# Attention over half units: the turn of the negated maxima, the turn of the old outputs and the first value products moved to other steps

## The diff under test

TensorE turns the negated maxima at the end of step s = 2 (the third) instead of s = 5, and waits ahead of it for an older normalisation; ScalarE copies them in s = 3 instead of s = 6. The old outputs are turned at the end of s = 4 instead of s = 3, and normalised after the 22nd maximum of the half unit instead of the 18th. The first part of the first values of a half unit moves from the end of s = 1 to the middle of s = 2; the second part of the last values of the half unit before moves from the end of s = 0 to the middle of s = 1; ScalarE's copy of the old sums comes one exponential later.

```diff
--- before.py
+++ after.py
@@ -691,9 +691,9 @@
                             act.wait_ge(scores, b * Z * NB + z * NB + n + 1)
                             act.activation(probs[:, step % PSLOTS, h, :], psum[:, S_BANK + n % S_RING, :],
                                            ACT.Exp).then_inc(exp_done, 1)
-                            if h == 1 and s == 1 and b * Z + z >= 1:
+                            if h == 2 and s == 1 and b * Z + z >= 1:
                                 copy_out(b * Z + z - 1)
-                            if h == 1 and s == 6 and (z + 1 < Z or not last):
+                            if h == 1 and s == 3 and (z + 1 < Z or not last):
                                 copy_max(b, z + 1)
                             if (z, s, h) == (2, 4, 1):
                                 gap_power(0, b)
@@ -960,23 +960,23 @@
                                       ring[rows, g, 0, h % HH, half * QH:(half + 1) * QH], start=True, stop=True).then_inc(scores, 1)
                             if ahead:
                                 max_block(b, y, n, False)
-                            if h == 1 and s != 1 and step >= 2:
+                            if h == 1 and s == 2:
+                                values(step - 2, 0)
+                            if h == 1 and step >= 2:
                                 values(step - 2, 1)
-                        if step:
+                        if step and s != 1:
                             values(step - 1, 0)
-                        if step and s == 0:
-                            values(step - 1, 1)
-                        if (z, s) == (4, 3):
+                        if (z, s) == (4, 2):
                             pe.wait_ge(ranks_copied[0], b + 1)
-                        if s == 5 and (z + 1 < Z or not last):
-                            if b * Z + z:
-                                pe.wait_ge(norm_done, b * Z + z)
+                        if s == 2 and (z + 1 < Z or not last):
+                            if b * Z + z > 1:
+                                pe.wait_ge(norm_done, b * Z + z - 1)
                             turn_max(b, z + 1)
                         if (z, s) == (3, 7):
-                            pe.wait_ge(nm_copied, b * Z + z + 2)
+                            pe.wait_ge(norm_done, b * Z + z)
                             rank(0, b, AUX_BANK)
-                        if b * Z + z and s == 3:
-                            turn_out(b * Z + z - 1, b * Z + z + 1)
+                        if b * Z + z and s == 4:
+                            turn_out(b * Z + z - 1, min(b * Z + z + 2, B * Z))
 
             for b in range(B):
                 attention(b, b == B - 1)
@@ -1450,7 +1450,7 @@
                             maximum(b, y, j)
                         if j == 2 and (z + 1 < Z or not last):
                             whole_maximum(b, z + 1)
-                        if b * Z + z and j == 4 * GH + 1:
+                        if b * Z + z and j == 5 * GH + 1:
                             normalise(b * Z + z - 1)
                         route_step(b, z, j, route)
```

## The computation

```python
xn = _layernorm(x, axis=-1)
q, k, v = (xn @ W.T + b, split into 16 heads of 8)
scores = jnp.einsum('bqhd,bkhd->bhqk', q * HEAD_DIM ** -0.5, k)
probs = jax.nn.softmax(scores, axis=-1)
out = jnp.einsum('bhqk,bkhd->bqhd', probs, v).reshape(b, s, d)
x = x + out @ Wo.T + bo + moe(xn)
```

## The kernel as it stood

| | before |
|---|---|
| median of 3 runs | 1351.59 us (1348.33 to 1354.19) |
| the profiled execution | 1349.52 us, span 1347.7 us |
| PE (TensorE) busy | 1175.9 us, 87% |
| DVE (VectorE) busy | 906.6 us, 67% |
| ACT (ScalarE) busy | 839.7 us, 62% |
| POOL (GpSimd) busy | 348.0 us, 26% |
| mean granted TensorE clock | 0.933 |

### Its profile

How to read it: one execution, slowest core, us unless ns; L and a number is a source line. 1 busy time by engine, 2 the same in 40 slices (tenths; PEclk the granted TensorE clock), 3 DMA queues, 4 the chain that set the end, 5 groups by cost and what they waited for, 6 DMA issues and landing times.

```text
span 1347.7 us, 27077 instructions
## 1 busy us (share of the span) xinstructions
PE 1175.9 (87%) x9393; PEld 564.5 (42%) x9393; DVE 906.6 (67%) x2086; ACT 839.7 (62%) x1530; POOL 348.0 (26%) x628
## 2 busy tenths in 40 slices
PE   3788899888898988999889989899889999999990
PEld 2521222222222222222222221477767777777770
DVE  4788989999999998989998970135634345444111
ACT  2513777788777887868877876434556646466440
POOL 4430010211210302112103023040451755633404
PEclk9865989999999998979998997899989999999995
DMA  9330000100100101001000040244321222322312
GB/s 318 137 124 25 12 16 27 33 16 20 42 26 2 41 27 35 12 23 42 26 3 17 2 135 25 71 128 120 115 64 52 86 69 72 99 70 61 94 33 70
DMA packets 84859, 80.37 MB, mean 60 GB/s; under 512 B 10590, under 2 KB 70294, under 8 KB 84729
## 3 DMA queue, kind: packets, MB, share of 16 engines
q1 hardware_dynamic: 75004, 61.42, 15.1%
q0 software_dynamic: 8192, 16.79, 4.2%
q10 hardware_dynamic: 1536, 0.43, 0.2%
HBM read 42.53 MB, written 35.69 MB: 58 GB/s over the span
## 4 chain that ended last, share of the span: by engine, by line
PE 55%; DVE 17%; ACT 9%; issue 6%; DMA 5%; SPq 5%; POOL 3%; POOLq 0%; ACTq 0%; DVEq 0%
PE psum L925 13%; DVE mpart L1399 12%; PE psum L959 11%; PE psum L1113 5%; PE psum L1091 5%; SPq L396 4%; PE psum L898 3%; DMA ring<-nmT 3%; ACT probs L692 3%; PE psum L1104 3%; PE psum L1010 3%; PE psum L1146 2%; POOL v_all L571 2%; PE psum L938 1%; PE psum L1164 1%
## 5 line engine op out<-in xcount | busy, mean ns | idle before, releaser
L1399 DVE TENSOR_REDUCE mpart<-psum 128x1 f32<-128x512 f32 x1024 | 631.0, 682 | 51.5 <-PE psum L898 49.1
L692 ACT ACTIVATE probs<-psum 128x512 f32<-128x512 f32 x1024 | 552.3, 596 | 169.2 <-PE psum L959 162.6
L898 PE MATMUL psum<-ring 51*128 51x512 bf16 x1024 | 361.2, 408 | 25.9 <-DVE mpart L1399 17.8
L959 PE MATMUL psum<-ring 51*128 51x512 bf16 x1024 | 327.4, 398 | 34.1 <-DMA ring<-nmT 26.2
L925 PE MATMUL psum<-probs,v_all 128*9 128x256 f32 x4096 | 328.1, 400 | 18.4 <-ACT oT L680 18.4
L504 POOL TENSOR_TENSOR pool_pause<-ident 128x1 f32<-128x1 f32 x172 | 35.0, 204 | 644.3 <-DVE mx L1406 591.4
L707 ACT ACTIVATE probs<-psum 128x512 f32<-128x512 f32 x168 | 98.0, 595 | 136.3 <-PE psum L1104 82.0
L571 POOL DMA_INDIRECT v_all<-outs_dram,row_of x128 | 124.2, 970 | 190.1 <-DMA outs_dram<-probs 146.6
L959 PEld LDWEIGHTS psum<-ring 51*128 51x128 bf16 x1024 | 66.1, 94 | 249.3 <-ACT probs L692 193.3
L925 PEld LDWEIGHTS psum<-probs,v_all 128*9 128x9 f32 x4096 | 66.1, 89 | 182.2 <-issue 105.1
L898 PEld LDWEIGHTS psum<-ring 51*128 51x128 bf16 x1024 | 86.4, 94 | 125.1 <-DVE mpart L1399 112.0
(11 more groups left out here) (204 smaller groups left out, 1025.5 us busy)
## 6 DMA issues: line engine op xcount, KB each, us to landing
probs<-rows_dram SPq DMA_DIRECT2D x48, 256.0 KB, 3.1
outs_dram<-probs SPq DMA_DIRECT2D x48, 256.0 KB, 2.4
rows_dram<-ring SPq DMA_DIRECT2D x12, 512.0 KB, 8.4
qk_parts_dram<-attn SPq DMA_DIRECT2D x8, 768.0 KB, 3.6
ring<-qk_parts_dram SPq DMA_DIRECT2D x64, 96.0 KB
ring<-qk_parts_dram SPq DMA_DIRECT2D x64, 64.0 KB
x_sb<-_attn_hidden_states_dram SPq DMA_DIRECT2D x4, 512.0 KB, 6.9
ring<-qk_parts_dram SPq DMA_DIRECT2D x64, 32.0 KB
```

Source lines behind the costliest of these rows:

```text
L692: act.activation(probs[:, step % PSLOTS, h, :], psum[:, S_BANK + n % S_RING, :], ACT.Exp).then_inc(exp_done, 1)
L898: pe.matmul(psum[:, A_BANK + j % A_RING, :], ring[rows, g, 0, h % HH, q0:q0 + P], ring[rows, g, 1, h % HH, kh * BANK:(kh + 1) * BANK], sta ...
L959: pe.matmul(psum[:, S_BANK + n % S_RING, :], ring[rows, g, 1, h % HH, s * P:(s + 1) * P], ring[rows, g, 0, h % HH, half * QH:(half + 1) * ...
L1399: return dve.tensor_reduce(mpart[:, y % 2, kh, h, qt:qt + 1], psum[:, A_BANK + j % A_RING, :], AX.X, ALU.max).then_inc(amax_done, 1)
```

## Forecast, written ahead of the run

The prediction took VectorE's row maxima to set the pace; 27 us from TensorE's two waits plus 4 us from its clock made 31 us, so 1320 us, range 1298 to 1340 us.

## Timing with the edit

Faster: a run takes 3.8% less time than it did.

| | before | changed |
|---|---|---|
| median | 1352.15 us (1348.33 to 1354.19) | 1301.47 us (1295.47 to 1302.4) |
| the profiled execution | 1349.52 us, span 1347.7 us | 1301.36 us, span 1299.5 us |
| DVE busy | 906.6 us, 67% | 904.0 us, 70% |
| PE busy | 1175.9 us, 87% | 1167.4 us, 90% |
| mean granted TensorE clock | 0.933 | 0.955 |

The changed kernel takes 0.9619 of the time of the kernel before (95% interval 0.9583 to 0.9655), 51 us less. The forecast was 1320 us, 31 us less: the direction is as forecast and the time lies inside its range of 1298 to 1340 us, near the lower end, but 20 us more came back than the sum held.

What follows compares the result with a forecast made beforehand.

Steps and rivals of the forecast that it cites:

- the sum: Whole kernel: 27 us back on VectorE plus 4 us from TensorE's clock, 31 us in all.
- What bounds the loop: Attention loop: VectorE's row maxima set the pace, 32 of 682 ns or 21.8 us per half unit.
- The wait for the stores of the negated maxima: TensorE, each half unit: 20.3 us in all, expected to go whole, as copy and stores get about 8 us more.
- the wait for the copy of the old sums: TensorE, each half unit: 17.8 us in all for ScalarE's copy, two thirds or 12 us expected back.
- No new wait from GpSimd: Negating the maxima: about 2.2 us and the signals, against 6 us of VectorE maxima meanwhile, so no new wait.
- the rival in which this turn waits for GpSimd: Every half unit: TensorE waits for GpSimd by 1 us more than is saved, about 1381 us; slower given 0.06.
- the clock: Last half unit: without its wait TensorE's clock may stay up, saving about 12 us, of which 4 were counted.
- the waits inside the loop: TensorE's two waits in each half unit: 32 us removed, of which VectorE should get back some 27.

## Looking back

### Why the prediction was right in direction and 20 us short in size

**What bounds the loop: right.** The forecast took VectorE's row maxima as what sets the pace of the attention loop, and they do. In the changed kernel they take 628.1 us with 17.1 us of idle time before them, and the 642.4 us from the first score product to the last maximum hold only 16.6 us in which VectorE does nothing, against 50.8 us before.

**The wait for the stores of the negated maxima would go whole: right.** From 160 to 860 us TensorE lost 20.3 us to it; in the changed kernel none, and only the 4.7 us at the very start of the loop remain.

**Two thirds of the wait for the copy of the old sums would go: too little.** It went from 17.8 us to 0.4 us. One more score product and its exponential between the copy's place and its use hid all of it.

**No new wait from GpSimd: right.** GpSimd had negated and split the maxima in time in every half unit. The turn of the negated maxima in the changed kernel (count, durations; then what its engine's idle time before it ended with):

```profile
L904 PE MATMUL psum<-ident_bf,nm x32: 229/230/287, 118.5 to 772.0; 128*128 128x128 bf16 x32
its engine sat idle before it (us, times) until:
  issue: 13.8, 32
```

Only issue stands ahead of it, the same 13.8 us as before; the rival in which this turn waits for GpSimd did not come about.

**The term that was mis-sized is the clock.** The sum gave 27 us to the waits inside the loop and 4 us to the clock, and it gave the clock only to the last half unit (one of the loop's 32 rounds). The measured 51 us has two causes of about equal size: the waits' own time, and a low clock of TensorE that came with them. The kernel before spent 52.6 us of its loop up to the last maximum, and 27.3 us behind it, at 1.2 GHz; the changed kernel 8.0 us, its ramp at the start, and none. When the waits of the kernel before were left in place and only filled with products that nobody reads, the clock stayed at 1.00 behind the ramp and 30 us came back (1356.27 to 1326.25 us, ratio 0.9771 with an interval of 0.9735 to 0.9806), against 51 us with the change. In the profiles, filling gave 13.9 us up to the last maximum and 11.8 us behind it; the change gave 23.2 us and 3.6 us more than that, which is what the waits themselves cost, together with anything that the filling itself held up. So the waits were worth about 27 us in all, 23 of them up to the last maximum, where the sum had 27, and the clock 26 to 30 us, where the sum had 4. Of the clock's part, the 11.8 us at the end are the 12 us that the forecast had worked out as possible there and then counted at a third; the 13.9 us in the loop before it had no term at all.

Why the clock fell is what the reading of the profile missed. None of these waits is long: those for the stores were at most 1.4 us inside the loop, those for the copy 0.7 us. But they came in most half units (22 and 30 times), and once in each of the four batches TensorE also waits 1.3 us for VectorE, which is then doing steps of the routing. Of the seven falls of the clock of the kernel before between 160 us and its last maximum, four stand within 3 us behind that wait. At 524 us, for instance, TensorE had waited 1.31 us, and then a maximum product took 0.60 us where 0.39 us are usual.

The same wait of 1.3 us is there four times in every kernel that was profiled. With the wait for the stores removed, three of the four falls behind it remained; with the wait for the copy removed, all four; with both removed, or both filled, none. So in these profiles, one of each kernel, a fall followed the routing's wait only where at least one of the other two was left as it was. What brought on the other three falls, near 415, 582 and 596 us, is not shown.

The sum of the idle time does not decide it. Between the first score product and the last maximum TensorE stood idle (the stretch less its busy time) for 65.8 us before, and for 24.3 us after; but with the waits filled it was 44.2 us, and the clock stayed up, and with the value products alone moved 43.3 us, with 40.3 us at the lower clock. The Trainium skill, page "TensorE: Matmul & The Clock Gate", section "A second HAM failure mode: psum-queue depth-cycling", describes such a pattern in another kernel: short, frequent idle moments between groups of products make the clock swing between its half and its full rate. The trace agrees, with some 44 us of the lower clock behind the ramp, in a loop whose repeated waits are 1.4 us or less.

A slower TensorE then no longer keeps three banks ahead of VectorE: with 1.04 us for eight value products where 0.62 us are usual, VectorE runs dry, so the lower clock costs time even where VectorE sets the pace. In the seven falls, 44.2 us in all, VectorE was busy for 29.1 us, or 66%, against 95% of the rest from 160 us to the last maximum. By these shares the falls cost some 13 us, an estimate close to the 13.9 us that filling gave back there.

**The two halves.** With the early turn of the maxima alone the kernel took 1316.21 us (37.6 us gained) and had 18.2 us at the lower clock in its loop and none behind it; with the moved value products alone 1336.90 us (16.9 us gained). Measured by their waits, 20.3 and 17.8 us, the two would have shared the gain almost evenly. The early turn gained more than twice as much, because it alone took most of the low clock away; the profile of the value half, its longest execution, kept 40.3 us in the loop and 65.5 us behind it. The mean clock over the whole span says the same of every execution: 0.952 to 0.956 with the early turn alone, 0.920 to 0.937 with the value products alone, 0.921 to 0.934 for the kernel before beside them.

### What to carry to other kernels

Where the matrix engine waits a little in every round, read its granted clock over those stretches as well as the waits: here waits of about a microsecond that return in most rounds cost about as much through the clock as by their own length. To tell the two apart, leave the waits and fill them with products that nobody reads; what comes back is the clock's. And a transposition, copy and store that the next round's first product needs belongs as early in the round as its data allow, with its own time as slack.

### What the runs showed of the hardware that was not expected

How long the clock stays down is not settled. In the changed kernel with the last two turns of the maxima put back to their late place, it fell behind a wait at the start of the last half unit and came back after some 10 us; in the kernel before it stayed down for about 27 us of that last stretch; and with the value products alone moved it was down for 65.5 us of the last 68.2 us, with TensorE shown busy for 34.73 us of the first 35 us. What brings it back was not tried.

The executions of the kernel before scatter with it: 1345.65 us at a mean clock of 0.938 and 1364.65 us at 0.921. Their spans, 1343.8 and 1362.8 us, hold 2 x (1 - clock) x span = 166.6 and 215.3 us at the lower clock; 19 us for 48.7 us, or 0.39 us for each; a straight line through all fourteen executions of that kernel beside the experiments has 0.36. The 71.9 us less of it in the changed kernel's attention (79.9 to 8.0) would be 26 to 28 us by these prices, an estimate that agrees with the 26 to 30 us found by filling the waits.
